# Results of the routed experts normalised one block per two iterations, the gate in the epsilon of the norm

## The chip, the cores and the metric

One core of a Trainium2 chip runs the whole program. The metric is the device time of one execution in microseconds (us), lower is better. Engines: PE (TensorE, matmul), DVE (VectorE), ACT (ScalarE), POOL (GpSimd) and SP (SyncE, which issues most DMAs). Each works through its own instructions in order and waits on semaphores for the others.

## The reference

Input x is 16 batches of 256 tokens with 128 features (4096 tokens). Four steps follow one another, each as x + layernorm(step(layernorm(x))), with layernorm (v - mean) / sqrt(var + 1e-5) over the features:

```python
x = x + ln(attention0(ln(x)))        # 16 heads of 8, with an output projection
x = x + ln(routed_experts(ln(x)))    # 8 experts, top 1: gate * (relu(x W1 + b1) W2 + b2)
x = x + ln(attention1(ln(x)))        # 16 heads of 8, causal, with biases
x = x + ln(two_experts_and_shared(ln(x)))
# the gate of a token is the softmax probability of the expert it goes to
```

The change concerns the layernorm after the routed experts, which the kernel works off inside the second (causal) attention.

## The kernel before, in words

The tokens lie in SBUF as `x`, 32 tiles of 128 tokens by 128 features. The stages are: first attention, routed experts (tokens sorted by expert, gathered in 39 tiles, computed, scattered back to DRAM as `routed_y`), second attention, last feed-forward.

**The attention as a pipeline.** `run_attention` (L556) runs iterations i = -4 to 16. In iteration i batch i is attended, batch i+1 has its row maxima folded, i+2 is scored, i+3 projected, i+4 normalised (`prepare`), and batch i-1 finished. Iterations -4 to 1 are written out, 2 to 9 are two turns of a hardware loop (`Fori`, L564) of four iterations each, 10 to 16 are written out again. In this text the iterations -4 to -1 are called the fill: in them PE has no batch to attend yet.

**Slots.** An iteration of the causal attention has 12 slots (0 to 11). In each, PE issues the transposed scores of the attended batch (`scores_T`, L1548), then the scores of the batch whose maxima are wanted (`scores`, L1532), with other steps at their own slots: the transposition of the normalised input at slot 0 (L1513), the projection of q and k at slot 2 (L1520), the transposition of the late half of the finishing batch at slot 3 (L1586), the projection of v at slot 6 (L1528), the transposition of the maxima at slot 9 (L1504). DVE's list (`iteration`, L1205) takes one row maximum a slot (`row_max`, L1155), and at their slots the split of the projected q and k (L1147, slot 3), the reciprocal and product of the late half (L1171, L1175, slot 4), the statistics and moments of the finishing batch (slots 5 and 6), v's bias (L1162, slot 6), and the statistics and moments of the next input (L1129 to L1139, slots 7 and 8). The scores use two PSUM banks (`S_BANKS`), so PE's scores of one slot wait for the row maximum of two slots before (L1537).

POOL's list (L805) is, in order: the split of q and k into three parts (L768 to L772), the split of the maxima (L781 to L787, after the maximum of slot 6), the norm of the next input (L756 to L761), the norm of the finishing batch (L794 to L803). SP sends q and k through DRAM into `q_stack` and `k_stack`, and the maxima of the next batch from `mT` into `q_stack` (L611); the first transposed scores of an iteration wait for the latter (L1554).

**The results of the routed experts.** SP loads them back in 8 blocks of four tiles (512 tokens, L680). A block k goes through these steps: ACT scales each tile by its tokens' gate (`gate_results`, L1042), DVE takes the statistics of four tiles (L1092), then the moments (four aggregations, then variance + epsilon at L1102 and the negated mean at L1103, two instructions of 128x4), POOL raises the variance to -1/2 (`route_post`, L741, seen as L739), DVE normalises the four tiles (L1117), POOL adds the block to x (`route_add`, L748). Batch b may be prepared once block b // 2 has been added (`x_routed`, L1393). Block 0 is done ahead of iteration -4. `RESULTS_IN` (L481) says in which iteration the others are done, and `RESULT_SLOTS` (L1121) behind which row maxima DVE's three steps stand: slots 2, 3 and 6 for the first block of an iteration, slots 4, 5 and 9 for a second one.

Of the kernel before, what the change touches and what calls it, by code (L numbers as in the profile page):

```python
# [7 lines left out]
ALU = mybir.AluOpType  # L8
# [3 lines left out]
P = 128  # L12
# [6 lines left out]
EPS = 1e-5  # L19
# [9 lines left out]
RING = 4  # L29
# [74 lines left out]
class RoutedSignals:  # L104


    def __init__(self, sem):
# [32 lines left out]
        self.gated = sem("r_gated")  # L140
# [11 lines left out]
        self.loaded = [sem(f"r_loaded{k}") for k in range(BLOCKS)]  # L152
# [125 lines left out]
def sandwich_kernel(nc, x_in, w_qkv0, w_o, b_o, r_w, r_b, fw1, fb1, fw2, fb2, w_qkv1, b_qkv1,  # L278
                    gate_w, ew1, eb1, ew2, eb2, sw1, sb1, sw2, sb2, out):
    with ExitStack() as ctx:  # L280
# [72 lines left out]
        gate = sb("gate", [P, TILES])[:]  # L353
# [127 lines left out]
        RESULTS_IN = {-3: (1,), -2: (2, 3), -1: (4, 5), 0: (6, 7)}  # L481
# [74 lines left out]
        def run_attention(eng, a, iteration, before=lambda i: None):  # L556
# [3 lines left out]
            for i in range(-4, 2):  # L560
                before(i)
                iteration(*attention_schedule(a, i, i), i)
# [11 lines left out]
        def _(sp):  # L574
# [32 lines left out]
            def attention(a):  # L607
# [35 lines left out]
                def iteration(prepare, project, find_max, fold_max, attend, finish, i=None):  # L643
# [35 lines left out]
            for k in range(BLOCKS):  # L679
                sp.dma_start(results[:, k * TPK:(k + 1) * TPK, :],  # L680
                             routed_y[k * BLOCK:(k + 1) * BLOCK, :].rearrange("(t p) d -> p t d", p=P)).then_inc(rt.loaded[k], 16)
# [23 lines left out]
        def _(pool):  # L705
# [35 lines left out]
            def route_post(k):  # L741
                pool.wait_ge(rt.post_ve, 2 * (k + 1))
                power(r_rstd[:, TPK * k:TPK * (k + 1)], r_ve[:, TPK * k:TPK * (k + 1)]).then_inc(rt.post_pow, 1)
# [6 lines left out]
            def attention(a, before=lambda i: None):  # L750
# [54 lines left out]
                def iteration(prepare, project, find_max, fold_max, attend, finish, i=None):  # L805
                    results_in = RESULTS_IN.get(i, ()) if a.causal else ()
# [6 lines left out]
                    for k in results_in[:1]:  # L813
                        route_post(k)
# [12 lines left out]
                    for k in results_in[1:]:  # L827
                        route_add(k)
# [99 lines left out]
        def _(act):  # L928
            def attention(a, before=lambda i: None):
# [47 lines left out]
                def iteration(prepare, project, find_max, fold_max, attend, finish, i=None):  # L977
# [70 lines left out]
            def neighbours(i):  # L1048
                if i == -4:
# [744 lines left out]
```

## Time and profile before

| | us |
|---|---|
| median of three runs | 989.12 (988.32 to 991.66) |
| the profiled execution | 986.74 |
| its span, first to last instruction | 984.7 |

Busy share of the span: PE 85%, DVE 56%, ACT 48%, POOL 46%. The mean granted clock of TensorE is 0.931 of full speed. The first attention ends near 345 us, the routed experts near 478, the fill of the second attention runs from there to 535.9, its iterations 0 to 16 from there to some 785, the last feed-forward to the end.

How to read it: the busy share is an average over stages with different limits, so each stage is read by itself, with the busy time by stretches, the waits by pair (who waited for whom), and the instructions in order of time. Starts are more reliable than ends for PE, whose ends are modelled. "issue" is time in which an engine waited for nothing that the profile shows.

### The profile page before, as it was taken

To read this page: it belongs to the slowest core of one execution; us is meant where nothing else is said; L and a number is where in the kernel's file an instruction comes from. 1 tells how busy PE (TensorE), PEld (TensorE's weight loads), DVE (VectorE), ACT (ScalarE), POOL (GpSimd) and SP (SyncE) were. 2 spreads that over 40 slices of the span, in tenths; PEclk is the share of its full clock that TensorE was granted. 3 is DMA by queue.
4 is the path that set the end of the run, shared out by engine and by line. 5 is a ranking of instruction groups with operands and counts; after the bars stand their busy time and mean duration, and the time that the engine had idled before them with its cause. 6 is when DMAs were issued, how large, how long until landed. Compare 5 with 4: busy or idle time off the path is not lost.

```text
span 984.7 us, 21640 instructions
## 1 busy us (share of the span) xinstructions
PE 840.7 (85%) x7074; PEld 558.3 (57%) x7074; DVE 555.8 (56%) x1631; ACT 470.9 (48%) x957; POOL 451.0 (46%) x647
## 2 busy tenths in 40 slices
PE   2459999999999527888248999999999999999995
PEld 1235555555555316777224566666666567777774
DVE  2447888888789373333257866666666532223321
ACT  1027767677766302333222555555555644444442
POOL 4224545454533216777355554545453443333440
PEclk9959999999999757999755999999999999999998
DMA  2676333333322024777633233333333000000000
GB/s 62 174 178 173 112 91 108 92 103 96 101 68 67 12 107 158 292 282 274 193 98 101 77 104 98 102 96 99 99 100 91 4 1 11 12 11 11 11 11 22
DMA packets 68524, 95.96 MB, mean 97 GB/s; under 512 B 8038, under 2 KB 55430, under 8 KB 63846
## 3 DMA queue, kind: packets, MB, share of 16 engines
q1 hardware_dynamic: 65958, 89.95, 29.5%
q0 software_dynamic: 2496, 5.12, 2.0%
q8 instruction: 39, 0.64, 0.3%
q14 instruction: 31, 0.25, 0.1%
HBM read 51.74 MB, written 19.33 MB: 72 GB/s over the span
## 4 chain that ended last, share of the span: by engine, by line
PE 66%; DVE 9%; POOL 9%; issue 6%; DMA 5%; SPq 3%; ACT 1%; POOLq 0%; DVEq 0%; ACTq 0%
PE banks L1576 12%; PE banks L1561 10%; PE banks L1543 10%; PE banks L1751 8%; PE banks L1742 7%; PE banks L1558 4%; PE banks L1520 3%; POOL routed_y L846 3%; PE banks L1540 3%; POOL work L839 3%; PE banks L1586 3%; DVE nmax L1155 2%; DMA q_stack<-qk_dram 2%; DMA work<-routed_x,token 1%; PE banks L1734 1%
## 5 line engine op out<-in xcount | busy, mean ns | idle before, releaser
L1155 DVE TENSOR_REDUCE nmax<-banks 128x2 f32<-128x512 f32 (+1 forms) x448 | 299.8, 686 | 135.5 <-PE banks L1543 132.5
L963 ACT ACTIVATE stage<-banks 128x512 f32<-128x512 f32 x448 | 261.6, 598 | 165.3 <-PE banks L1561 163.0
L1543 PE MATMUL banks<-k_stack,q_stack 72*128 72x256 bf16 (+1 forms) x1024 | 180.9, 271 | 25.1 <-DMA q_stack<-qk_dram 19.6
L1561 PE MATMUL banks<-q_stack,k_stack 75*128 75x256 bf16 (+1 forms) x1024 | 173.3, 262 | 0.0
L1576 PE MATMUL banks<-stage,v 128*32 128x256 f32 (+1 forms) x2048 | 149.9, 364 | 0.5 <-ACT work L970 0.3
L1543 PEld LDWEIGHTS banks<-k_stack,q_stack 72*128 72x128 bf16 x1024 | 91.9, 101 | 65.8 <-DVE nmax L1155 23.5
L1561 PEld LDWEIGHTS banks<-q_stack,k_stack 75*128 75x128 bf16 x1024 | 85.5, 98 | 64.2 <-ACT stage L963 33.8
L1751 PEld LDWEIGHTS banks<-late 128*128 128x128 f32 x768 | 98.9, 192 | 38.2 <-issue 38.2
L768 POOL TENSOR_TENSOR work<-work 128x512 f32<-128x512 f32 x32 | 37.0, 1156 | 161.9 <-DVE work L1147 161.9
L1065 ACT ACTIVATE late<-banks,late 128x512 f32<-128x512 f32 x96 | 66.0, 687 | 83.1 <-PE banks L1742 83.1
L1751 PE MATMUL banks<-late 128*128 128x128 f32 x768 | 99.8, 275 | 0.0
L1742 PE MATMUL banks<-late 128*128 128x512 f32 x192 | 95.9, 595 | 0.0
L1540 PE MATMUL banks<-mask_q,ident_bf 128*128 128x256 bf16 (+1 forms) x192 | 62.5, 326 | 8.5 <-DVE nmax L1155 7.2
L1576 PEld LDWEIGHTS banks<-stage,v 128*32 128x32 f32 x2048 | 40.3, 108 | 50.0 <-issue 32.3
L1558 PE MATMUL banks<-mask_k,ident_bf 128*128 128x256 bf16 (+1 forms) x192 | 61.1, 318 | 1.9 <-DMA q_stack<-mT 1.7
L1423 DVE TENSOR_TENSOR late<-banks,late 128x512 f32<-128x512 f32 x8 | 5.5, 692 | 89.8 <-PE banks L1751 89.8
L1370 DVE TENSOR_SCALAR work<-banks,late 128x128 f32<-128x128 f32 x78 | 23.8, 348 | 55.3 <-PE banks L1676 55.3
L794 POOL TENSOR_TENSOR post_rstd<-post_ve,neg_half 128x2 f32<-128x2 f32 x32 | 22.6, 707 | 59.7 <-DVE post_nmean L1203 59.7
L970 ACT ACTIVATE work<-banks 128x512 f32<-128x512 f32 x64 | 38.2, 597 | 22.0 <-PE banks L1576 20.5
L893 POOL TENSOR_TENSOR late<-late,neg_half 128x4 f32<-128x4 f32 x8 | 8.1, 1017 | 87.3 <-DVE late L1433 87.3
L839 POOL DMA_INDIRECT work<-routed_x,token x39 | 37.9, 971 | 20.3 <-issue 11.3
L846 POOL DMA_INDIRECT routed_y<-stage,owner x39 | 38.5, 987 | 16.2 <-issue 9.1
(199 smaller groups left out, 1267.7 us busy)
## 6 DMA issues: line engine op xcount, KB each, us to landing
late<-late SPq DMA_DIRECT2D x39, 578.0 KB
k_stack<-qk_dram SPq DMA_DIRECT2D x96, 192.0 KB
q_stack<-qk_dram SPq DMA_DIRECT2D x96, 192.0 KB
qk_dram<-work SPq DMA_DIRECT2D x64, 192.0 KB, 2.3
late<-L_ffn_W SPq DMA_DIRECT2D x16, 256.0 KB, 7.0
late<-routed_y SPq DMA_DIRECT2D x8, 256.0 KB, 5.3
out<-x SPq DMA_DIRECT2D x7, 256.0 KB, 2.3
routed_x<-xn SPq DMA_DIRECT2D x4, 256.0 KB, 2.3
```

What stands on the lines that cost most here:

```text
L839: pool.indirect_dma_start(s_x[:, ring, :], None, routed_x, bass.IndirectOffsetOnAxis(token[:, s:s + 1], 0))\
L846: pool.indirect_dma_start(routed_y, bass.IndirectOffsetOnAxis(owner[:, s:s + 1], 0), s_y[:, ring, :], None)\
L963: act.activation(probs[:, m % RING, j:j + heads, q0:SEQ], ps_st[:, a.bank(b, u, T_BANKS), 0:heads * (SEQ - q0)].rearrange("p (h q) -> p h ...
L1065: act.activation(f_h[:, u % 4, :], hidden_bank(u), ACT.Relu, bias=mb1[:, u // FC, u % FC:u % FC + 1])\
L1155: dve.tensor_reduce(nmax[:, b.pair, qt, h:h + heads], ps_s[:, a.bank(b, u, S_BANKS), :].rearrange("p (h k) -> p h k", h=heads), AX.X, ALU.max,
L1540: pe.matmul(bank[:, :, keys - P:keys], ident_bf[:], mask_q[:].unsqueeze(1).to_broadcast([P, heads, P]), start=True, stop=False, skip_group ...
L1543: last = pe.matmul(bank[:, h, :], q_stack[0:STACK, b.ring, h0 + h, qt * P:(qt + 1) * P], k_stack[0:STACK, b.ring, h0 + h, 0:keys], start=n ...
L1558: pe.matmul(bank[:, :, 0:P], ident_bf[:], mask_k[:].unsqueeze(1).to_broadcast([P, heads, P]), start=True, stop=False, skip_group_check=True)
L1561: last = pe.matmul(bank[:, h, :], k_stack[0:SHIFT + PARTS, b.ring, h0 + h, kt * P:(kt + 1) * P], q_stack[0:SHIFT + PARTS, b.ring, h0 + h, ...
L1576: last = pe.matmul(ps_o[VW * j:VW * (j + 1), quarter % 2, q0:SEQ], v[:, b.ring, kt, quarter * HPQ + j, :], probs[:, m % RING, j, q0:SEQ], ...
L1742: pe.matmul(hidden_bank(u), mw1[:, m, c * P:(c + 1) * P], f_xT[:, pair, m, :], start=True, stop=True)\
L1751: last = pe.matmul(y_bank(pair)[:, t, :], f_h[:, u % 4, t * P:(t + 1) * P], mw2[:, m, c, :], start=u == 0 and t == 0, stop=u == UNITS - 1, ...
```

## The change

The gate of a token scales its whole result row, and the row is normalised right after. With g the gate, (g y - g m) / sqrt(g² v + eps) = (y - m) / sqrt(v + eps / g²). The scaling (32 ACT instructions) and its semaphore go; the sort keeps eps / g² (`gate_eps`, with 1 / g the sum of the exponentials) in place of g, and the moments add it, tensor by tensor, in place of the constant. DVE's statistics wait for the load of the block, no longer for ACT.

The blocks are also spread: block 0 stays ahead of iteration -4 and block 1 in -3; block 2 is done in -1, block 3 in 1, and blocks 4 to 7 inside the hardware loop in iterations 3, 5, 7 and 9, always behind slots 2, 3 and 6, so that their tile numbers and counts there come from a register. Before, blocks 2 and 3 were done in -2, 4 and 5 in -1, 6 and 7 in 0.

```diff
-        self.loaded = [sem(f"r_loaded{k}") for k in range(BLOCKS)]
+        self.loaded = [sem(f"r_loaded{k}") for k in range(4)]
+        self.loaded_rest = sem("r_loaded_rest")
-        RESULTS_IN = {-3: (1,), -2: (2, 3), -1: (4, 5), 0: (6, 7)}
+        RESULTS_IN = {-3: (1, 1), -1: (2, 0), 1: (3, 1)}
...
             with eng.Fori(0, turns) as turn:
                 for j in range(RING):
-                    iteration(*attention_schedule(a, turn * RING + (2 + j), 2 + j))
+                    results_of = (turn * (RING // 2) + (4 + j // 2), j // 2) if a.causal and j % 2 else None
+                    iteration(*attention_schedule(a, turn * RING + (2 + j), 2 + j), None, results_of)
...  POOL, iteration
                     if project:
                         split_low(project)
-                    for k in results_in[:1]:
-                        route_post(k)
+                    if result is not None:
+                        route_post(result[0])
                     if fold_max:
                         split_max(fold_max)
-                    for k in results_in[1:]:
-                        route_post(k)
-                    for k in results_in[:1]:
-                        route_add(k)
+                    if result is not None:
+                        route_add(result[0])
                     if prepare:
                         pre_norm(prepare)
                     if finish:
                         post_norm(finish)
-                    for k in results_in[1:]:
-                        route_add(k)
...  ACT
-            def gate_results(k):
-                act.wait_ge(rt.loaded[k], 16)
-                for t in range(k * TPK, (k + 1) * TPK):
-                    act.activation(results[:, t, :], results[:, t, :], ACT.Copy, scale=gate[:, t:t + 1]).then_inc(rt.gated, 1)
...
-            attention(att[1], neighbours)
+            attention(att[1])
...  DVE
-                dve.tensor_scalar(r_ve[:, block], r_mv[:, pair, :, 1], EPS, None, ALU.add).then_inc(ready, 1)
+                if gated:
+                    dve.tensor_tensor(r_ve[:, block], r_mv[:, pair, :, 1], gate_eps[:, block], ALU.add).then_inc(ready, 1)
+                else:
+                    dve.tensor_scalar(r_ve[:, block], r_mv[:, pair, :, 1], EPS, None, ALU.add).then_inc(ready, 1)
                 dve.tensor_scalar(r_nmean[:, block], r_mv[:, pair, :, 0], -1.0, None, ALU.mult).then_inc(ready, 1)
...
-                dve.wait_ge(rt.gated, TPK * (k + 1))
-                block_stats(k, k % 2, results, rt.post_stats)
+                if isinstance(k, int):
+                    dve.wait_ge(rt.loaded[k], 16)
+                else:
+                    dve.wait_ge(rt.loaded_rest, 16 * (BLOCKS - 4))
+                block_stats(k, pair, results, rt.post_stats)
...
-                for t in range(k * TPK, (k + 1) * TPK):
-                    dve.tensor_scalar(results[:, t, :], results[:, t, :], r_nmean[:, t:t + 1], r_rstd[:, t:t + 1],
-                                      ALU.add, ALU.mult).then_inc(rt.post_norm, 1)
-            RESULT_SLOTS = ({2: route_post_stats, 3: route_post_moments, 6: route_post_norm},
-                            {4: route_post_stats, 5: route_post_moments, 9: route_post_norm})
+                for t in range(TPK):
+                    tile = bass.ds(k * TPK + t, 1)
+                    rows = results[:, tile, :].rearrange("p a d -> p (a d)")
+                    dve.tensor_scalar(rows, rows, r_nmean[:, tile], r_rstd[:, tile], ALU.add, ALU.mult).then_inc(rt.post_norm, 1)
+            RESULT_SLOTS = {2: route_post_stats, 3: route_post_moments, 6: route_post_norm}
...  the sort
-                dve.reciprocal(gate, r_sum).then_inc(rt.gates, 1)
+                dve.scalar_tensor_tensor(gate_eps, r_sum, EPS, r_sum, ALU.mult, ALU.mult).then_inc(rt.gates, 1)
```

## Rows read from the trace of the kernel before

**Rows 1.** Busy time by stretch, iterations 0, 1: start:end, length, engines, granted clock.

```profile
541.00:558.50 17.50, 16.15 (x167) 9.43 (x166) 16.00 (x50) 8.91 (x17) 10.31 (x14) 0.99 0.30 90
...
558.50:574.80 16.30, 16.30 (x174) 10.33 (x173) 11.18 (x30) 9.35 (x19) 8.32 (x14) 1.00 0.30 90
```

**Rows 2.** Waits by pair, 558.5 to 755 us: us in total, times, longest.

```profile
DVE nmax L1155 <- PE banks L1543: 60.0, 85, 1.5
```

**Rows 3.** In order of time, DVE, loop iteration: start, us, instruction, [idle before].

```profile
625.20 0.69 DVE L1155 TENSOR_REDUCE nmax<-banks 128x2 f32<-128x512 f32 x1 [1.46 <-PE banks L1543]
...
626.91 0.42 DVE L1147 CAST work<-work 128x512 bf16<-128x512 f32 x1
...
627.24 0.25 DVE L1171 RECIPROCAL o_rden<-banks 128x16 f32<-128x16 f32 x1
...
627.74 0.68 DVE L1155 TENSOR_REDUCE nmax<-banks 128x2 f32<-128x512 f32 x1
...
628.87 0.69 DVE L1155 TENSOR_REDUCE nmax<-banks 128x2 f32<-128x512 f32 x1 [0.46 <-PE banks L1543]
...
631.78 0.67 DVE L1155 TENSOR_REDUCE nmax<-banks 128x4 f32<-128x512 f32 x1
```

**Rows 4.** In order of time, PE, the same iteration: scores of slots 6, 9.

```profile
629.45 0.27 PE L1540 MATMUL banks<-mask_q,ident_bf 128*128 128x256 bf16 x1
...
633.23 0.39 PE L1540 MATMUL banks<-mask_q,ident_bf 128*128 128x512 bf16 x1
```

**Rows 5.** In order of time, ACT and DVE, block 0 ahead of iteration -4.

```profile
481.32 2.44 ACT L1046 ACTIVATE late<-late,gate 128x128 f32<-128x128 f32 x8 [7.51 <-DMA late<-routed_y]
...
482.63 0.87 DVE L1092 BATCH_NORM_STATS2 r_st<-late 128x6 f32<-128x128 f32 x4 [7.28 <-ACT late L1046]
```

**Rows 6.** Line 1046 (ACT's scaling): ns min/median/max, first and last start.

```profile
L1046 ACT ACTIVATE late<-late,gate x32: 386/392/401, 481.3 to 534.9; 128x128 f32<-128x128 f32 x32
```

**Rows 7.** In order of time, PE and POOL, iterations -2 to 0.

```profile
515.82 0.61 PE L1540 MATMUL banks<-mask_q,ident_bf 128*128 128x512 bf16 x1 [2.75 <-DVE nmax L1155]
...
519.65 0.39 PE L1540 MATMUL banks<-mask_q,ident_bf 128*128 128x256 bf16 x1 [0.51 <-DVE nmax L1155]
...
530.49 0.21 POOL L781 CAST nmax_parts<-nmax 128x32 bf16<-128x32 f32 x1 [0.42 <-DVE nmax L1155]
...
535.86 0.39 PE L1558 MATMUL banks<-mask_k,ident_bf 128*128 128x256 bf16 x1 [0.43 <-DMA q_stack<-mT]
```

**Rows 8.** Chain of waits, start, us: projections, a late transposition.

```profile
539.88 1.69 PE banks L1520 x4
...
558.50 0.92 PE banks L1520 x4
...
574.83 0.92 PE banks L1520 x4
...
625.50 0.44 PE banks L1586 x4
```

**Rows 9.** In order of time, DVE and PE, iteration 0 with blocks 6, 7.

```profile
543.92 0.42 DVE L1147 CAST work<-work 128x512 bf16<-128x512 f32 x1
...
545.58 0.68 DVE L1155 TENSOR_REDUCE nmax<-banks 128x2 f32<-128x512 f32 x1
...
549.03 1.10 DVE L1117 TENSOR_SCALAR late<-late,r_nmean,r_rstd 128x128 f32<-128x128 f32 x4
...
546.32 0.28 PE L1540 MATMUL banks<-mask_q,ident_bf 128*128 128x256 bf16 x1 [0.40 <-DVE nmax L1155]
```

**Rows 10.** Chain of waits (start, us), iteration 0: four statistics.

```profile
546.26 0.78 DVE r_st L1092 x4
```

**Rows 11.** In order of time, POOL and DVE, iteration -1, moments of block 4.

```profile
525.97 1.15 POOL L768 TENSOR_TENSOR work<-work 128x512 f32<-128x512 f32 x1 [5.57 <-DVE work L1147]
...
526.21 0.93 DVE L1102 TENSOR_SCALAR r_ve<-r_mv 128x4 f32<-128x4 f32 x1
```

**Rows 12.** In order of time, POOL, in the loop: a wait by register count.

```profile
620.94 0.72 POOL L803 TENSOR_TENSOR x<-x,o 128x256 f32 x1 [0.27 <-POOL o L799]
```

More of the change, by code:

```diff
@@ L352, in sandwich_kernel @@
         r_rstd = sb("r_rstd", [P, TILES])[:]
-        gate = sb("gate", [P, TILES])[:]
+        gate_eps = sb("gate_eps", [P, TILES])[:]
         sorting = Region(work.sb)
@@ L561, in run_attention @@
                 before(i)
-                iteration(*attention_schedule(a, i, i), i)
+                iteration(*attention_schedule(a, i, i), i, RESULTS_IN.get(i) if a.causal else None)
             turns = (BATCHES - 5) // RING
@@ L641, in stack, with iteration @@
                             .then_inc(sig.stacked, 16)
-                def iteration(prepare, project, find_max, fold_max, attend, finish, i=None):
+                def iteration(prepare, project, find_max, fold_max, attend, finish, i=None, result=None):
                     if i == BATCHES - 2 and not a.causal:
@@ L680, in _ @@
                 sp.dma_start(results[:, k * TPK:(k + 1) * TPK, :],
-                             routed_y[k * BLOCK:(k + 1) * BLOCK, :].rearrange("(t p) d -> p t d", p=P)).then_inc(rt.loaded[k], 16)
+                             routed_y[k * BLOCK:(k + 1) * BLOCK, :].rearrange("(t p) d -> p t d", p=P))\
+                    .then_inc(rt.loaded[k] if k < 4 else rt.loaded_rest, 16)
             after(sp, rt.y_sb, SLOT_TILES)
@@ L803, in post_norm, with iteration @@
                     pool.tensor_tensor(xs, xs, t[:, q], ALU.add).then_inc(sig.x_out, 1)
-                def iteration(prepare, project, find_max, fold_max, attend, finish, i=None):
-                    results_in = RESULTS_IN.get(i, ()) if a.causal else ()
+                def iteration(prepare, project, find_max, fold_max, attend, finish, i=None, result=None):
                     routes = {} if a.causal else {13: ((), (0, 1)), 14: ((2,), (3, 4)), 15: ((5, 6), ())}
@@ L975, in onT_out, with iteration @@
                     act.activation(onT[:], ps_shared[a.shared["on"]][:, 0:SEQ], ACT.Copy).then_inc(sig.onT_sb, 1)
-                def iteration(prepare, project, find_max, fold_max, attend, finish, i=None):
+                def iteration(prepare, project, find_max, fold_max, attend, finish, i=None, result=None):
                     for slot in range(a.slots):
@@ L1093, in block_stats, with block_moments @@
                         .then_inc(stats, 1)
-            def block_moments(k, pair, stats, aggregated, ready):
+            def block_moments(k, pair, stats, aggregated, ready, gated=False):
                 wait_alone(dve, stats, TPK * (k + 1), consts)
@@ L1203, in post_moments, with iteration @@
                     dve.tensor_scalar(post_nmean[:, q, :], post_mv[:, q, :, 0], -1.0, None, ALU.mult).then_inc(sig.post_ve, 1)
-                def iteration(prepare, project, find_max, fold_max, attend, finish, i=None):
+                def iteration(prepare, project, find_max, fold_max, attend, finish, i=None, result=None):
                     for slot in range(a.slots):
@@ L1233, in iteration @@
                                     step(steps[i, slot])
-                        for k, steps in zip(RESULTS_IN.get(i, ()) if a.causal else (), RESULT_SLOTS):
-                            if slot in steps:
-                                steps[slot](k)
+                        if result is not None and slot in RESULT_SLOTS:
+                            RESULT_SLOTS[slot](*result)
                 run_attention(dve, a, iteration, before)
@@ L1601, in project_out, with iteration @@
                     last.then_inc(sig.y_ps, 1)
-                def iteration(prepare, project, find_max, fold_max, attend, finish, i=None):
+                def iteration(prepare, project, find_max, fold_max, attend, finish, i=None, result=None):
                     if finish:
```

26 lines of the change are left out of this document (10 added, 16 removed).

## The prediction

> **What bounds the kernel now.** Read the busy time by stretches first, for the second attention's iterations. In iteration 1 PE is busy 16.30 of 16.30 us at the full clock, DVE 11.18; in iteration 0, which carries two result blocks, PE is busy 16.15 of 17.50 [rows 1]. So from iteration 1 on PE sets the pace, and any wait of PE there is lost for good. The waits by pair then show how the others stand to it: from 558.5 to 755 us DVE waited 60.0 us for PE's scores, 85 times, about 5 us in each of twelve iterations [rows 2]. That sounds like room for the 14 DVE instructions of a block. But the room lies in pieces, and what counts is one deadline: the scores have two banks, so the scores of slot s can't start before the row maximum of slot s-2 has been read. Read next the instructions in order of time on DVE [rows 3] and PE [rows 4] for one iteration of the loop, the one that starts near 620.7: between slots 2 and 7 DVE waits seldom and little. Ahead of iteration 0, in the fill, PE is not the bound: there a chain runs from the loaded results through DVE and POOL to the normalised input, and on to scores, maxima and the small DMA that opens iteration 0 [rows 5, 7].
>
> **What leaves the fill.** (a) Block 0. ACT scales its four tiles from 481.32, and DVE's statistics start at 482.63, when the fourth is done: 1.31 us on the chain, since nothing else is ready then [rows 5]. DVE can now start when the load lands: gain 1.3. The 32 scalings are 12.5 us of ACT (32 x 0.392) [rows 6], but the other 28 lie ahead of their use beside idle time, so the rest gains nothing. What is late next is the load itself, which is not changed.
> (b) Iterations -2 and -1. Blocks 2 and 3 leave -2 and blocks 4 and 5 leave -1, while block 2 enters -1, in the slots of block 4. PE waits 2.75 us in -2 for a maximum that DVE gives late, behind block 2's norm and both blocks' moments, and 0.51 at the start of -1, behind block 3's norm. In -1, POOL's split of the maxima waits 0.42 for the last maximum, which stands behind block 5's statistics and moments; the power of the remaining block is what POOL does then, so no more than this wait goes [rows 7]. These lie one after the other on the way to the DMA that opens iteration 0 at 535.86 [rows 7]: 2.75 + 0.51 + 0.42 = 3.7. Least 2.75, the first alone; most 3.7 and 0.8 more, if TensorE's clock rises earlier with the gap closed: the projection of iteration 0, at 1.2 GHz, took 1.69 against 0.92 at 2.4 GHz [rows 8], and one such projection stands behind the gap.
> (c) Iteration 0 loses two blocks and gets none. From its projection to the next it takes 558.50 - 539.88 = 18.62 against 16.33 for iteration 1. Of these 2.29 us 0.77 is the low clock of that projection, and iteration 0 does without one transposition of 0.44 that iteration 1 has, so the blocks cost 2.29 - 0.77 + 0.44 = 1.96 [rows 8]. Gain 1.9; least 1.35, PE's idle time there [rows 1].
> Sum of the gains: 1.3 + 3.7 + 1.9 = 6.9 us (5.4 to 7.7).
>
> **What enters the steady iterations.** Blocks 3 to 7 now lie in iterations 1, 3, 5, 7 and 9, one each, with the DVE steps behind the maxima of slots 2, 3 and 6. A DVE instruction starts about 0.08 before the end of the one ahead (626.91 + 0.42 - 627.24) [rows 3], so starts are compared.
> Slot 2: the maximum starts at 625.20 and frees DVE 0.61 later, at 625.81; four statistics take 0.78 [rows 10]; the maximum of slot 3 starts at 626.59, and the split of the projection at 627.20 instead of 626.91.
> Slot 3: in iteration 0, from that split to the next maximum with the moments between, 545.58 - 543.92 = 1.66 passed [rows 9]; in the loop the next instruction starts 0.33 behind it [rows 3]. So the reciprocal of the late half starts at 627.20 + 1.66 = 628.86, 1.62 late, and the maximum of slot 4 at 627.74 + 1.62 = 629.36. It ends 0.69 later, and PE starts 0.05 after that (546.32 against 545.58 + 0.69 in iteration 0 [rows 9]): the scores of slot 6 at 630.10 instead of 629.45 [rows 4]. PE loses 0.65.
> Slot 6: from the maximum of slot 4 to that of slot 7 take 4.04 us, with 0.52 of them DVE's wait ahead of slot 5 (628.87 - 627.74 - 0.61) [rows 3]; that wait is used up, and four norms come in at 1.03 (1.10 less the overlap [rows 9]): 4.04 - 0.52 + 1.03 = 4.55, so 633.91. Its end plus 0.05 lets the scores of slot 9 start at 634.65 instead of 633.23 [rows 4]: 1.42 late in all, the 0.65 among them. From there DVE catches up, and PE keeps the loss. Price of a block: 1.42; five: 7.1.
> Bounds: below, half of what two blocks left idle on PE in iteration 0, 1.35 / 2 = 0.68 each [rows 1], 3.4 in all. Above: in the four blocks inside the loop three DVE waits go by a count in a register; the nearest row is POOL's such wait, 0.27 [rows 12], so up to 0.8 more a block and 7.1 + 3.2 = 10.3. I take 7.1, nearest to iteration 0, where the same instructions stood.
> Part of the 1.66 is a hold: the small DVE instruction at 526.21 took 0.93, to 527.14, and POOL's large subtraction ran from 525.97 to 527.12 [rows 11]. In the new form the first of the two small instructions takes two tensors; the second is unchanged and would meet the same hold. The Trainium skill (SBUF — State Buffer, Who interferes with whom) says why: VectorE in a two-port mode, or with two SBUF inputs against a GpSimd read, shares a port pair with GpSimd, and whoever comes second is blocked to the end; the trace agrees (527.14 against 527.12). By it the hold stays; without it a block would cost about 0.85 less and the five 2.9.
>
> **What costs nothing.** The product that replaces the reciprocal of the gate stands at the end of the sort, where POOL's gathers lead. SP issues the same eight loads; the last four share a semaphore, and are first needed in iteration 3. On POOL the power stands ahead of the split of the maxima, the add ahead of the next input's norm, which PE needs at the next slot 0: iteration 0 carried two of each with POOL busy 10.31 of 17.50 [rows 1]. If that cover fails, PE waits at slot 0, inside the upper bound. The adds are finished an iteration before the batches that read them are prepared.
>
> **Sum.** 7.1 - 6.9 = +0.2 us. The profiled execution took 986.74 (span 984.7, 2.04 around it), 2.38 under the median of the runs; so it would become 986.9, and the median 989.3.
>
> **The rivals.** R1, faster: DVE's room covers more in the loop than I count, and a block costs PE 0.68 as in iteration 0's idle time: 3.4 - 6.9 = -3.5, 985.6. For it speak the 5 us of waits in each iteration [rows 2]; against it that iteration 0 had no finishing batch, whose two statistics, moments and reciprocal now share the same slots.
> R2, slower: register counts and addresses make DVE's steps in the loop longer, 0.8 a block in four blocks, all ahead of slot 9: 10.3 - 6.9 = +3.4, 992.5. It decides once DVE is behind PE at slot 4, which by my count it is. Against it: other DVE instructions in the loop that work by register keep the spacing they have outside it.
> R3, slower: TensorE's clock falls at the new waits. In the fill the low level held from 535.86 [rows 7] to the end of the projection at 541.57 [rows 8], 5.7 us, of which half, 2.9, was lost; five falls cost 14, so 1003. Against it: iteration 0 idled 1.35 us and its clock stayed at 0.99 [rows 1]. The Trainium skill (TensorE: Matmul & The Clock Gate, Part 1) has the clock halved after idle time and given back by activity; that rule speaks against new waits in a full stretch, and no wait of iteration 0 bears it out.
>
> **How the numbers follow.** Forecast, both sides nearly cancelling: 0.57; R1 0.25; R2 0.14; R3 0.04. A measurement can tell some 0.3%, 3 us, so the forecast is no change, R1 faster, R2 and R3 slower: 0.25, 0.57, 0.18. Range: 989.1 - 7.7 + 3.4 = 984.8 to 989.1 - 5.4 + 10.3 = 994.0; it holds R1 and R2 and leaves R3 out.
>
> **What would show it.** Of (a): statistics of block 0 right behind the load. Of (b): no wait of 2.75 in iteration -2, and iteration 0 opening some 5 us earlier. Of (c): 1.9 less from projection to projection. Of the price: iterations 1, 3, 5, 7 and 9 at 17.75, the even ones at 16.33, with PE waits at slots 6 and 9 only. Odd iterations at 17.0 would be R1, at 18.5 R2, a clock below 1.00 between 560 and 720 R3. I am wrong if the loop's odd iterations come out near 16.4, or if the fill gives back less than 5 us.

## The result, and the profile after

| | before | after |
|---|---|---|
| median, 20 runs each (us) | 988.05 (984.64 to 992.17) | 983.45 (981.22 to 988.99) |
| ratio of after to before | | 0.9953, 95% interval 0.9938 to 0.9969 |
| the profiled execution | 986.74 | 983.29 |
| its span | 984.7 | 981.5 |
| load of block 0 to projection of iteration -3 | 14.14 | 12.87 |
| iterations -3 to 0, projection to projection | 65.90 | 58.81 |
| iterations 1 to 9 | 147.21 | 152.63 |
| iterations 10 and 11 | 32.41 | 32.39 |

The changed kernel is faster by 0.47% (0.31 to 0.62%), some 4.6 us. "No change" was forecast, and 983.45 lies 1.4 us below the range. The forecast stood on a median of three runs, 989.12; the 20 runs give 988.05, so 1.1 of the 5.9 us between 989.3 and 983.45 belong to that base. The lower four rows are differences of starts in the two traces; an iteration is counted from its projection of q and k to the next. They add up to 259.66 before and 256.70 after: 2.96 us less, where the sum had +0.2. The fill gave back more than was forecast and the steady iterations cost less.

Of the 4.6 us, 2.96 lie in this stretch. The other parts of the two profiled executions, which the change leaves nearly alone, differ both ways: 1.89 less ahead of the load, 1.65 more behind iteration 11. The profiled execution of before is also 1.3 us under its median, that of after 0.2. None of this is shown to come from the change: in the traces below the load starts between 476.41 (after) and 484.32 (experiment 1), and at 483.73 in experiment 6, whose program is the changed kernel's up to there. So this stretch decides below; what is left of the median's difference, about 1.6 us, isn't settled.

Iterations 0 and 1 and a long stretch of the loop, after (busy time by stretch, columns as in [rows 1]):

```profile
532.00:548.00 16.00, 16.00 (x169) 10.15 (x168) 10.13 (x23) 9.17 (x18) 5.74 (x10) 0.98 0.32 92
548.00:565.40 17.40, 16.43 (x176) 10.45 (x174) 13.99 (x45) 9.40 (x19) 10.53 (x16) 1.00 0.35 100
560.00:720.00 160.00, 155.76 (x1637) 99.36 (x1637) 116.52 (x335) 90.78 (x172) 87.53 (x141) 1.00 0.33 98
```

Iteration 0 is full now, where 1.35 us were idle [rows 1]. Iteration 1 has the idle time instead, 17.40 - 16.43 = 0.97, and the clock stays at 1.00.

One loop iteration with a block on PE, after (in order of time, as [rows 4]; scores are L1529, transposed scores L1547, the projection L1509, the transposition of the maxima L1493):

```profile
615.79 1.08 PE L1509 MATMUL banks<-xnT,wqkv 128*128 128x256 f32 x4
...
622.11 0.28 PE L1529 MATMUL banks<-mask_q,ident_bf 128*128 128x256 bf16 x1 [0.45 <-DVE nmax L1145]
...
625.66 0.30 PE L1493 MATMUL banks<-ident_bf,nmax_parts 128*64 128x128 bf16 x2
...
626.48 0.39 PE L1529 MATMUL banks<-mask_q,ident_bf 128*128 128x512 bf16 x1 [0.52 <-DVE nmax L1145]
...
629.72 0.28 PE L1529 MATMUL banks<-mask_q,ident_bf 128*128 128x256 bf16 x1
...
630.05 0.27 PE L1547 MATMUL banks<-mask_k,ident_bf 128*128 128x256 bf16 x1
```

The two waits stand at slots 6 and 9, as forecast. The projection of the same iteration before:

```profile
623.75 1.08 PE L1520 MATMUL banks<-xnT,wqkv 128*128 128x256 f32 x4
```

So the scores of [rows 4] stood 5.70 and 9.48 behind it; after, it is 6.32 and 10.69: 0.62 and 1.21 late. Yet the iteration takes 17.38 against 16.36, only 1.02 more. The last two lines of the changed kernel's view show where the rest comes back: from the scores of slot 11 to the transposed scores of the next slot 0 it takes 0.33 (in before 0.53, shown with experiment 7).

The same iteration on DVE and POOL, after (in order of time, as [rows 3] and [rows 11]):

```profile
617.85 0.86 DVE L1074 BATCH_NORM_STATS2 r_st<-late 128x6 f32 x4
...
619.55 0.38 DVE L1081 BATCH_NORM_AGGREGATE r_mv<-r_st 128x2 f32<-128x6 f32 x4
...
619.72 1.15 POOL L770 TENSOR_TENSOR work<-work 128x512 f32<-128x512 f32 x1 [5.94 <-DVE work L1137]
...
620.08 0.81 DVE L1085 TENSOR_TENSOR r_ve<-r_mv,gate_eps 128x4 f32 x1
...
621.37 1.28 DVE L1145 TENSOR_REDUCE nmax<-banks 128x2 f32<-128x512 f32 x2
...
624.34 1.10 DVE L1109 TENSOR_SCALAR late<-late,r_nmean,r_rstd  x4
...
625.75 0.67 DVE L1145 TENSOR_REDUCE nmax<-banks 128x4 f32<-128x512 f32 x1
```

The small instruction at 620.08 ends at 620.89, with POOL's subtraction (619.72 + 1.15 = 620.87): the hold is there, now on an instruction with two tensors. The Trainium skill (SBUF — State Buffer, Who interferes with whom) has whichever comes second on the shared port pair blocked to the end of the other; the trace agrees.

The fill on PE, after (in order of time, as [rows 7]):

```profile
502.88 2.08 PE L1509 MATMUL banks<-xnT,wqkv 128*128 128x256 f32 x4 [0.47 <-ACT xnT L935]
...
514.47 1.64 PE L1509 MATMUL banks<-xnT,wqkv 128*128 128x256 f32 x4
...
531.96 1.48 PE L1509 MATMUL banks<-xnT,wqkv 128*128 128x256 f32 x4
```

The wait of 2.75 [rows 7] is gone, and so are the 0.51 and 0.42. The projections at the head of iterations -1 and 0 took 1.91 and 1.90 in this view before; now 1.64 and 1.48, since the granted clock rose inside them (it is 0.58 in the stretch from 514 to 516 and 0.81 from 532 to 534). Not every wait shrank: in iteration -1 PE waits 1.48 us for POOL's split of the maxima (at 524.39), where it waited 0.71 before (at 532.13). Busy time around the first, after and then before (columns as in [rows 1]):

```profile
512.00:514.00 2.00, 2.00 (x11) 1.30 (x10) 1.33 (x2) 0.38 (x1) 0.61 (x1) 0.50 0.25 53
514.00:516.00 2.00, 2.00 (x9) 1.51 (x7) 1.33 (x2) 0.00 (x0) 0.00 (x0) 0.58 0.57 176
516.00:518.00 2.00, 1.27 (x10) 0.65 (x8) 1.53 (x6) 0.84 (x2) 0.00 (x0) 1.00 0.49 164
```

```profile
514.00:516.00 2.00, 0.18 (x1) 0.13 (x2) 1.97 (x10) 0.00 (x0) 1.68 (x2) 0.50 0.50 142
...
522.00:524.00 2.00, 2.00 (x8) 1.00 (x7) 0.50 (x1) 0.84 (x2) 0.00 (x0) 0.50 0.41 127
524.00:526.00 2.00, 0.99 (x8) 0.57 (x8) 2.00 (x10) 0.00 (x0) 0.03 (x1) 0.94 0.00 0
```

After, PE was busy without a break ahead of the rise. Before, it stood nearly idle from 514 to 516, and the clock rose only in the stretch from 524, behind the projection that would have gained by it.

### The profile page after: what moved, and what is told of

Its sections match the earlier page's. It is cut to its first block, busy times and chain, and to the rows that moved or that the text cites. A ratio compares the mean times of both kernels' runs of the same rounds, so it can differ in the third digit from the quotient of the medians.

```text
span 981.5 us, 21665 instructions
## 1 busy us (share of the span) xinstructions
PE 839.3 (86%) x7074; PEld 559.0 (57%) x7074; DVE 555.2 (57%) x1631; ACT 461.3 (47%) x925; POOL 450.6 (46%) x647
## 4 chain that ended last, share of the span: by engine, by line
PE 63%; DVE 9%; POOL 8%; DMA 8%; issue 6%; SPq 4%; ACT 1%; POOLq 0%; DVEq 0%; ACTq 0%
PE banks L1565 11%; PE banks L1550 9%; PE banks L1532 9%; PE banks L1740 8%; PE banks L1731 8%; PE banks L1547 3%; DMA q_stack<-qk_dram 3%; PE banks L1509 3%; PE banks L1529 3%; PE banks L1575 2%; POOL routed_y L843 2%; DVE nmax L1145 2%; POOL work L836 2%; DMA work<-routed_x,token 2%; PE banks L1665 1%
## 5 line engine op out<-in xcount | busy, mean ns | idle before, releaser
L1529 PE MATMUL banks<-mask_q,ident_bf 128*128 128x256 bf16 (+1 forms) x192 | 61.8, 322 | 9.9 <-DVE nmax L1145 8.3
L1547 PE MATMUL banks<-mask_k,ident_bf 128*128 128x256 bf16 (+1 forms) x192 | 61.1, 318 | 1.6 <-DMA q_stack<-mT 1.4
```

The lines of the kernel that those rows point to most:

```text
L1529: pe.matmul(bank[:, :, keys - P:keys], ident_bf[:], mask_q[:].unsqueeze(1).to_broadcast([P, heads, P]), start=True, stop=False, skip_group ...
L1547: pe.matmul(bank[:, :, 0:P], ident_bf[:], mask_k[:].unsqueeze(1).to_broadcast([P, heads, P]), start=True, stop=False, skip_group_check=True)
```

## The experiments

Starts of projections in each trace, in us. "Load" is from the load's issue to the projection of iteration -3, "fill" iterations -3 to 0, "odd" and "even" the means of iterations 3, 5, 7, 9 and of 2, 4, 6, 8. Ratios are to the kernel before, run beside each.

| kernel | median | ratio (95%) | load | fill | odd | even |
|---|---|---|---|---|---|---|
| before | 988.05 | | 14.14 | 65.90 | 16.36 | 16.37 |
| after | 983.45 | 0.9953 (0.9938 to 0.9969) | 12.87 | 58.81 | 17.38 | 16.43 |
| 1 gate alone | 986.29 | 0.9963 (0.9940 to 0.9986) | 12.62 | 66.34 | 16.33 | 16.37 |
| 2 move alone | 986.39 | 0.9969 (0.9952 to 0.9986) | 14.09 | 59.94 | 17.39 | 16.42 |
| 3 no loop blocks | 980.05 | 0.9909 (0.9877 to 0.9941) | 12.50 | 58.86 | 16.34 | 16.38 |
| 4 written out | 983.84 | 0.9962 (0.9932 to 0.9991) | 12.96 | 59.02 | 17.38 | 16.25 |
| 5 no hold | 984.27 | 0.9969 (0.9943 to 0.9994) | 12.62 | 58.72 | 17.35 | 16.43 |
| 6 gaps | 979.57 | 0.9897 (0.9869 to 0.9925) | 12.80 | 57.56 | 16.37 | 16.39 |
| 7 maxima a slot earlier, on before | 985.75 | 0.9968 (0.9947 to 0.9989) | 14.16 | 65.97 | 16.17 | 16.17 |
| 8 both 6 and 7 | 975.83 | 0.9880 (0.9848 to 0.9912) | 12.80 | 58.22 | 16.17 | 16.17 |
| 9 moments early | 979.14 | 0.9897 (0.9865 to 0.9928) | 12.69 | 57.70 | 16.46 | 16.43 |
| 10 norm late, power first | 985.99 | 0.9986 (0.9965 to 1.0007) | 12.86 | 61.44 | 17.09 | 16.37 |
| 11 norm late alone | 982.75 | 0.9950 (0.9923 to 0.9977) | 12.82 | 58.70 | 16.98 | 16.40 |

**1. The gate alone**: the epsilon algebra on the kernel before, blocks in their old places.

```diff
...
-                dve.tensor_scalar(r_ve[:, block], r_mv[:, pair, :, 1], EPS, None, ALU.add).then_inc(ready, 1)
+                if gated:
+                    dve.tensor_tensor(r_ve[:, block], r_mv[:, pair, :, 1], gate_eps[:, block], ALU.add).then_inc(ready, 1)
...
-                dve.wait_ge(rt.gated, TPK * (k + 1))
+                dve.wait_ge(rt.loaded[k], 16)
...
```

> Only the gate's way into the norm is changed: blocks stay in the iterations of the kernel before (two each in -2, -1 and 0), ACT scales nothing, the moments add eps / g squared. Theory M (the gain comes from moving five blocks out of the fill and iteration 0; the algebra gives only ACT's first scaling, 1.3 us): 1.3 us below the kernel before, statistics of block 0 right behind the load, iterations -2, -1 and 0 as before at 14.9, 18.8 and 18.7 from projection to projection. Theory A (the algebra carries the gain, because 32 scalings leave ACT): about 4 us below, with iteration -1 and 0 shorter.

Block 0's statistics stand right behind the load (in order of time, this kernel, as [rows 5]):

```profile
487.10 0.87 DVE L1076 BATCH_NORM_STATS2 r_st<-late 128x6 f32<-128x128 f32 x4 [5.71 <-DMA late<-routed_y]
```

The load's stretch fell by 1.52, the fill rose by 0.44, the loop stayed: in all 1.3 us by the trace, as theory M had it. The 28 other scalings did lie beside idle time.

**2. The move alone**: blocks in the places of the change, ACT's scaling kept in iterations -4 to 0.

```diff
-        RESULTS_IN = {-3: (1,), -2: (2, 3), -1: (4, 5), 0: (6, 7)}
+        RESULTS_IN = {-3: (1, 1), -1: (2, 0), 1: (3, 1)}
...
-                dve.wait_ge(rt.gated, TPK * (k + 1))
+                dve.wait_ge(rt.gated, TPK * (k + 1) if isinstance(k, int) else TILES)
```

> Only the places of the blocks are changed: as in the changed kernel one block per two iterations, but ACT still scales all tiles, in the iterations -4 to 0 where it did before. Theory M: 3.3 us below the kernel before (the changed kernel plus 1.3), iterations -2, -1 and 0 at 11.6, 17.5 and 16.1, iterations 1, 3, 5, 7, 9 at 17.4. Theory A: no more than 1 us from the kernel before.

Iterations -2 to 0 fell from 52.31 to 46.35, by 5.96, where (b) and (c) had 5.6; the odd iterations rose as in the changed kernel. The clock rose later than there, behind the projection of iteration -1 (order of time, then busy time by stretch):

```profile
516.25 1.91 PE L1516 MATMUL banks<-xnT,wqkv 128*128 128x256 f32 x4
...
534.35 2.02 PE L1516 MATMUL banks<-xnT,wqkv 128*128 128x256 f32 x4
```

```profile
518.00:520.00 2.00, 1.85 (x10) 1.00 (x8) 1.16 (x4) 0.84 (x2) 0.00 (x0) 0.52 0.49 135
520.00:522.00 2.00, 1.19 (x9) 0.74 (x7) 1.97 (x9) 0.00 (x0) 0.68 (x1) 1.00 0.50 168
```

These two projections took 1.91 and 2.02, in the changed kernel 1.64 and 1.48. Its iterations -2 to 0 take 45.21, 1.14 less than here: -2 is 0.44 longer there (11.59 against 11.15), -1 and 0 are 0.61 and 0.97 shorter. So the two parts together gain 2.96 in the stretch, where each alone gains 1.26 and 0.60, and theory M's 3.3 for this run missed. Why the clock rises later in this trace isn't shown.

**3. Without the blocks in the loop**: the changed kernel with blocks 4 to 7 left out, so that half of the tokens go without the results of the routed experts.

```diff
-                    results_of = (turn * (RING // 2) + (4 + j // 2), j // 2) if a.causal and j % 2 else None
+                    results_of = (turn * (RING // 2) + (4 + j // 2), j // 2) if a.causal and j % 2 and False else None
...
-                dve.wait_ge(rt.x_out, b.x + 1)
+                dve.wait_ge(rt.x_out, b.x + 1 if isinstance(b.x, int) and b.x < 8 else 8)
```

> The changed kernel without the work of blocks 4 to 7, so tokens 2048 to 4095 don't get their routed results (left out on purpose: it prices four blocks in the loop). Price 1.04 a block (as the trace of the changed kernel shows it): 4.2 us below the changed kernel, some 979, and odd iterations 3 to 9 at 16.35 with a wait for the maxima's DMA at slot 0. Price 1.42 (as predicted): 5.7 us below. If the lost time were caught up elsewhere: under 2 us below.

The odd iterations of the loop are back at 16.34; iteration 1, with block 3, stays at 17.39. A block costs 1.04 (17.38 - 16.34), nearly all in its own iteration: the even ones differ by 0.05.

**4. The loop written out**: iterations 2 to 9 with constant tile numbers and counts.

```diff
+            if a.causal:
+                for i in range(2, 2 + RING * turns):
+                    before(i)
+                    iteration(*attention_schedule(a, i, i), i, (4 + (i - 2) // 2, (i - 2) // 2 % 2) if i % 2 else None)
...
+                return
...
-                if isinstance(k, int):
+                if isinstance(k, int) and k < 4:
```

> The changed kernel with iterations 2 to 9 of the second attention written out, so that tile numbers and counts of blocks 4 to 7 are constants. Rival R2 (registers make DVE's steps longer in the loop): odd iterations 3, 5, 7, 9 at 17.0 or less against 17.38, and 1.5 us or more below the changed kernel. Theory M (registers cost nothing here): odd iterations at 17.35 to 17.4, the same time within 1.5 us.

The odd iterations are unchanged to the hundredth, 17.38: in the changed kernel, counts and addresses from a register cost a block nothing. The hold covers what they cost, as experiment 10 shows. The even ones are 0.18 shorter, and that lies at slot 0: from the scores of slot 11 to the transposed scores of slot 0 they take 0.40 in the mean, in the changed kernel 0.59.

The fill is the same program as in the changed kernel and takes 59.02 against 58.81. But its iterations -2, -1 and 0 take 11.27, 17.80 and 16.36 (there 11.59, 17.49 and 16.13), and the projections of -1 and 0 1.91 and 1.65 (there 1.64 and 1.48). So one and the same program can miss the clock's rise with the projection of -1 or meet it, and the length of the fill hardly moves with that.

**5. The hold avoided**: statistics and moments together behind slot 2, POOL's power ahead of its split of q and k.

```diff
-            RESULT_SLOTS = {2: route_post_stats, 3: route_post_moments, 6: route_post_norm}
+            def route_post_both(k, pair):
+                route_post_stats(k, pair)
+                route_post_moments(k, pair)
+
+            RESULT_SLOTS = {2: route_post_both, 6: route_post_norm}
...  POOL
+                    if result is not None:
+                        route_post(result[0])
                     if project:
                         split_low(project)
-                    if result is not None:
-                        route_post(result[0])
```

> The changed kernel with the moments of a block right behind its statistics at slot 2, when POOL stands idle, and POOL's power ahead of its split of q and k; norms stay at slot 6. If the price of a block comes from the hold of the small instructions behind POOL's subtraction (theory H): no PE wait at slot 6, some 0.7 at slot 9 of which slot 0 gives back 0.2, odd iterations at 16.8 to 16.9 instead of 17.38, 2.5 us less over five blocks; the fill gains 2 to 3 us more, since the power leaves POOL's chain there: 977 to 978. If the price is DVE's plain work of 14 instructions (rival W), odd iterations stay within 0.2 of 17.38 and only the fill's part shows.

That missed: odd iterations at 17.35, and the fill at 58.72, 0.1 and not 2 to 3 us below the changed kernel. In order of time, this kernel, DVE and PE:

```profile
616.97 1.08 PE L1513 MATMUL banks<-xnT,wqkv 128*128 128x256 f32 x4
...
619.03 0.86 DVE L1074 BATCH_NORM_STATS2 r_st<-late 128x6 f32 x4
...
620.52 0.16 DVE L1085 TENSOR_TENSOR r_ve<-r_mv,gate_eps 128x4 f32 x1
...
620.75 0.69 DVE L1149 TENSOR_REDUCE nmax<-banks 128x2 f32<-128x512 f32 x1
...
622.92 0.28 PE L1533 MATMUL banks<-mask_q,ident_bf 128*128 128x256 bf16 x1
...
624.63 0.53 DVE L1196 TENSOR_SCALAR post_ve<-post_mv 128x2 f32<-128x2 f32 x1
...
627.62 0.39 PE L1533 MATMUL banks<-mask_q,ident_bf 128*128 128x512 bf16 x1 [0.81 <-DVE nmax L1149]
```

The instruction that was held took 0.16 instead of 0.81, and no wait is listed at slot 6. Its scores still start 0.25 late (622.92 - 616.97 = 5.95 against 5.70), where it was 0.62. But a hold came up on the finishing batch's moments (624.63), behind POOL's later split, and the wait at slot 9 grew from 0.52 to 0.81: its scores are 10.65 behind the projection, 1.17 late, where it was 1.21. Lateness that isn't used up at one deadline turns up at the next.

**6. The steps in DVE's gaps**: statistics and moments together (as in 5) behind slot 1, the norm behind slot 9, POOL's power first and its add last.

```diff
-            RESULT_SLOTS = {2: route_post_stats, 3: route_post_moments, 6: route_post_norm}
+            RESULT_SLOTS = {1: route_post_both, 9: route_post_norm}
```

> The changed kernel with DVE's steps where it waits longest for PE in a full iteration: statistics and moments behind slot 1 (it waits 1.46 us there, the steps take 1.37), norms behind slot 9 (waits 1.19, the steps take 1.03 to 1.4); POOL's power first, its add last. Theory D (what costs is a late row maximum at one of two deadlines, not DVE's work): odd iterations at 16.35 to 16.5, no PE wait at slots 6 and 9, five blocks for under 1 us instead of 5.2, the fill some 4 us shorter: 973 to 975. Rival W (work as such costs): odd iterations above 17.

The same work, and a block costs nothing: odd 16.37, even 16.39. The part on the fill missed: 57.56 is 1.25 and not 4 us less than in the changed kernel, so the time is 979.57 where 973 to 975 was expected. Busy time from 560 to 720, this kernel:

```profile
560.00:720.00 160.00, 159.65 (x1683) 101.32 (x1680) 120.45 (x354) 93.43 (x178) 91.64 (x147) 1.00 0.33 100
```

DVE is busier than in the changed kernel (120.45 against 116.52, as more iterations fit into the stretch), and PE is idle 0.35 instead of 4.24. What a block cost was the place of its steps on DVE and POOL, not its work; experiments 9 to 11 take the places apart.

**7. The maxima transposed a slot earlier, on the kernel before**

```diff
-            at = {"xn": 0, "qk": 2, "o_late": 3, "v": 6, "max": 9, "o_early": 10}
+            at = {"xn": 0, "qk": 2, "o_late": 3, "v": 6, "max": 8, "o_early": 10}
```

> The kernel before, with one change: PE transposes the maxima of the next batch in slot 8 instead of 9 of the second attention, so that their DMA is sent earlier. Theory S (each full iteration hides a wait of 0.2 us at slot 0 for that DMA, and a late iteration gets it back): iterations 1 to 9 at 16.1 to 16.2 instead of 16.34, some 2 us below the kernel before. Rival F (PE is simply full there): 16.3 to 16.4, or longer by a wait for POOL's split at slot 8, and the same time.

Every full iteration became 0.2 shorter. Scores of slot 11 and transposed scores of slot 0, in order of time, in the kernel before and then in this one:

```profile
636.47 0.27 PE L1540 MATMUL banks<-mask_q,ident_bf 128*128 128x256 bf16 x1
...
637.00 0.28 PE L1558 MATMUL banks<-mask_k,ident_bf 128*128 128x256 bf16 x1
```

```profile
636.26 0.27 PE L1540 MATMUL banks<-mask_q,ident_bf 128*128 128x256 bf16 x1
...
636.59 0.27 PE L1558 MATMUL banks<-mask_k,ident_bf 128*128 128x256 bf16 x1
```

0.53 against 0.33: the kernel before waited some 0.2 at slot 0 of each full iteration for the transfer of the maxima, although its row has no idle time and PE was put down as busy 159.77 of 160 us.

**8. Both**: experiment 6's places and the transposition at slot 8, on the changed kernel.

> Both together on the changed kernel: steps in DVE's gaps and the maxima transposed in slot 8. Theories D and S: the time of the run with the gaps alone less some 2 us, 971 to 973, odd and even iterations all at 16.1 to 16.3. Rival F: no less than with the gaps alone.

All iterations from 1 to 9 take 16.17 to 16.18, with the blocks in them. 975.83 us, above the 971 to 973 expected, is the best version: 1.2% (0.88 to 1.52%) below the kernel before.

**9. Moments early, norm in its place**: experiment 6 with the norm behind slot 6.

```diff
-            RESULT_SLOTS = {1: route_post_both, 9: route_post_norm}
+            RESULT_SLOTS = {1: route_post_both, 6: route_post_norm}
```

> The changed kernel with the block's statistics and moments behind the maximum of slot 1 (ahead of POOL's large subtraction), but the norm still behind slot 6; POOL's power ahead of its split of q and k, its add last. Only the second delay of the block is kept. Theory P (only a row maximum that misses its deadline costs anything): without the late moments the maximum of slot 4 is on time; four norms then put the maximum of slot 7 some 0.4 to 0.5 us late, and the scores of slot 9 have that much room, since in the kernel before that maximum started at 631.78 and with 0.67 and 0.05 was done at 632.50, 0.73 ahead of the scores at 633.23. So no PE wait at slots 6 or 9, odd iterations of the loop at 16.35, price 0. Rival Q (each step has a price of its own, and the two add up): the norm keeps its share, 1.04 - 0.45 = 0.6, odd iterations at 16.9 with a PE wait at slot 9.

Odd iterations at 16.46: the norm alone costs 0.1. In order of time, this kernel, the projection and slot 9:

```profile
619.80 1.08 PE L1513 MATMUL banks<-xnT,wqkv 128*128 128x256 f32 x4
...
629.58 0.39 PE L1533 MATMUL banks<-mask_q,ident_bf 128*128 128x512 bf16 x1 [0.22 <-DVE nmax L1149]
```

The scores of slot 9 are 9.78 behind the projection, late by 0.30, and 0.2 of it came back by the end. Theory P missed this wait but not by much in the price; Q, with 16.9, falls.

**10. Norm late, power first**: experiment 6 with statistics and moments behind slots 2 and 3.

```diff
-            RESULT_SLOTS = {1: route_post_both, 9: route_post_norm}
+            RESULT_SLOTS = {2: route_post_stats, 3: route_post_moments, 9: route_post_norm}
```

> The changed kernel with statistics behind slot 2 and moments behind slot 3, as there, but the norm behind slot 9; POOL's power ahead of its split of q and k, its add last. Only the first delay of the block is kept. Theory P: the scores of slot 6 are 0.62 us late as in the changed kernel, those of slot 9 start without a further wait, and the 0.2 us that the wait for the maxima's transfer at slot 0 takes in a full iteration is given back: price 0.62 - 0.2 = 0.4, odd iterations at 16.8. Rival Q: half of the price, 0.5, odd iterations at 16.85, with waits at both slots; rival T (moments late by the held step are the whole cost): 17.35.

All three missed: 17.09, with no wait at slot 6. In order of time, DVE, POOL, PE and ACT, this kernel, first two lines of iteration 1, then a loop iteration:

```profile
556.11 0.37 DVE L1081 BATCH_NORM_AGGREGATE r_mv<-r_st 128x2 f32<-128x6 f32 x4
...
556.67 0.25 DVE L1165 RECIPROCAL o_rden<-banks 128x16 f32<-128x16 f32 x1
...
622.75 0.37 DVE L1081 BATCH_NORM_AGGREGATE r_mv<-r_st 128x2 f32<-128x6 f32 x4
...
623.27 0.16 DVE L1085 TENSOR_TENSOR r_ve<-r_mv,gate_eps 128x4 f32 x1
...
623.50 0.26 DVE L1165 RECIPROCAL o_rden<-banks 128x16 f32<-128x16 f32 x1
...
623.76 1.02 POOL L741 TENSOR_TENSOR r_rstd<-r_ve,neg_half 128x4 f32 x1 [6.62 <-DVE r_nmean L1088]
...
624.75 1.16 POOL L770 TENSOR_TENSOR work<-work 128x512 f32<-128x512 f32 x1
...
629.15 0.30 PE L1497 MATMUL banks<-ident_bf,nmax_parts 128*64 128x128 bf16 x2 [0.78 <-POOL nmax_parts L789]
...
629.57 0.38 ACT L930 ACTIVATE mT<-banks 64x256 bf16<-64x256 f32 x1 [0.49 <-PE banks L1497]
```

With the power first, POOL's subtraction starts behind the moments, and nothing is held (0.16). The scores of slot 6 are then on time (5.75 behind the projection), with the moments where the change has them: the hold is what makes slot 6 late. But POOL's splits now wait for DVE's moments, and the transposition of the maxima waits 0.78 for POOL. Slot 0 has no wait all the same: ACT, which copies the transposed maxima to `mT` for the transfer, was free by then and started 0.42 behind the transposition, in the kernel before 0.68 (633.68 - 633.00).

With nothing held, the loop does show a price of registers: from the aggregations to the reciprocal the moments take 0.75, in iteration 1, which is written out, 0.56. Iteration 1 takes 16.80 against 17.09 (in experiment 5, 17.06 against 17.35). In the changed kernel both take 17.38, since there the held instruction ends with POOL's subtraction either way.

The edit had mixed two things, so experiment 11 followed.

**11. The norm late alone**: the changed kernel with POOL's power left where it is, its add last.

```diff
-            RESULT_SLOTS = {2: route_post_stats, 3: route_post_moments, 6: route_post_norm}
+            RESULT_SLOTS = {2: route_post_stats, 3: route_post_moments, 9: route_post_norm}
```

> The changed kernel with one edit of order: the norm of a block behind slot 9 instead of slot 6, so POOL's add comes last; statistics, moments and POOL's power stay in the places of the change, the held small instruction with them. Theory P (what costs is a row maximum past its deadline): the scores of slot 6 late by 0.62 as in the changed kernel; from there DVE has that much more time to the deadline of slot 9, so no wait there; 0.2 of it comes back at slot 0, where the transfer of the maxima is no longer waited for: price 0.42, odd iterations of the loop at 16.77. Rival Q (the norm costs nothing, the late moments are the whole price): 17.38 as in the changed kernel, with a wait at slot 9. Rival Q2 (only the sum of DVE's work counts): 17.38 too, with waits in other slots.

In order of time, DVE and PE, this kernel:

```profile
616.18 1.08 PE L1509 MATMUL banks<-xnT,wqkv 128*128 128x256 f32 x4
...
620.47 0.81 DVE L1085 TENSOR_TENSOR r_ve<-r_mv,gate_eps 128x4 f32 x1
...
622.50 0.28 PE L1529 MATMUL banks<-mask_q,ident_bf 128*128 128x256 bf16 x1 [0.45 <-DVE nmax L1145]
...
629.52 0.27 PE L1529 MATMUL banks<-mask_q,ident_bf 128*128 128x256 bf16 x1
...
630.03 0.28 PE L1547 MATMUL banks<-mask_k,ident_bf 128*128 128x256 bf16 x1
```

The scores of slot 6 stand 6.32 behind the projection, late by the same 0.62; slot 9 has no wait. Theory P got that right and the price wrong: 0.62 and not 0.42, since at slot 0 the distance of the kernel before is back (630.03 - 629.52 = 0.51). The wait at slot 6 lies ahead of the transposition of the maxima and shifts their transfer along: from that transposition to slot 0 it takes 3.98 here (from 626.05) and 4.00 in the kernel before (633.00 to 637.00). The wait at slot 9 lies behind it, so the transfer gains that time: 4.39 in the changed kernel (625.66 to 630.05). Together: 0.62 at slot 6, 0.59 more at slot 9 (1.21 - 0.62), less 0.2 at slot 0, make the 1.02 of the changed kernel.

## Why the prediction was wrong, point by point

- **What bounds the kernel**: right, PE from iteration 1 on, with DVE's row maxima as deadlines. Experiment 6 shows how much of the price hung on those deadlines: all but 0.13 us over iterations 1 to 9 (147.34 against 147.21).
- **(a), 1.3**: 1.27 measured; 1.52 with the gate alone.
- **(b) and (c), 5.6**: the failed step of the fill is their size. 7.09 measured. Iteration -2 gave 3.28, as said (2.75 + 0.51). Iteration -1 gave 1.28 for 0.42: the wait of 0.42 went, but 0.60 came ahead of POOL's split of q and k (5.07 behind the projection before, 4.47 after; the clock in the projection is 0.27 of it) and 0.27 inside its split of the maxima (1.59 before, 1.32 after), two terms that the sum put at nothing. Iteration 0 gave 2.54 for 1.9. The earlier clock was named as "0.8 more" and not taken; in the projections of -1 and 0 it makes 0.27 + 0.42 = 0.7 in this trace, nearly half of the 1.5 by which the fill was off. That the closed gap brings it isn't shown: in experiments 2 and 4 the gap was closed as well, and the projection of -1 took 1.91 as before. In experiment 4 these projections gave only 0.25, and the fill still 6.88.
- **The price, 1.42 a block**: the failed step of the loop is slot 9 and what follows it. The odd iterations take 17.38 and not 17.75: 1.02 a block in its iteration, 5.42 over iterations 1 to 9 instead of 7.1. Slot 6 was right: 0.62 for 0.65. Slot 9 came 1.21 late instead of 1.42, with 4.38 between the maxima of slots 4 and 7 (625.75 - 621.37) where the sum had 4.55. Of this 0.17, 0.11 is the spacing from the finishing batch's statistics to the maximum of slot 6: 0.50 in before, 0.39 here. In before that maximum (629.98) started 0.53 behind the start of its scores (629.45 [rows 4]), the distance that also stands where a wait for PE is listed (615.09 - 614.56, after); so a short wait was in the sum that no row named. And "PE keeps the loss" was wrong by 0.2, which came back at slot 0: the kernel before had a wait there that I took for work, since its stretches were listed as full.
- **The bounds**: the interval of the sum held the price (5.4 within 3.4 to 10.3) and the fill (7.09 + 1.27 = 8.36) was above its 7.7. Both errors, 1.5 and 1.7, make the kernel faster than forecast, and they are the 3.2 us between +0.2 and -2.96.
- **The hold**: there as said, 0.81 on the first of the two small instructions. That a block "would cost about 0.85 less" without it didn't follow: experiment 5 removed it and the price stayed, because slot 9 then collected the lateness (1.17 against 1.21).
- **R1**, faster: its time, 985.6, lay nearest, with the right sign but not the right mechanism; odd iterations at 17.0 did not come.
- **R2** (registers): falls with experiment 4, though not because registers are free: they make the moments 0.19 longer (experiment 10), and the hold covers that. **R3** (the clock falls): falls; 1.00 from 560 to 720 with waits of 0.45 and 0.52 in each odd iteration. The Trainium skill (TensorE: Matmul & The Clock Gate, Part 1) has a clock that falls after idle time; waits this short did not bring that about here.

## What to carry to other kernels

Work of an engine that isn't the bound costs what its place makes late: list the deadlines that the bounding engine has on it, and put the work behind the last one or where a wait is being served anyway. Follow a delay to the end of the iteration: one that lies ahead of a small transfer carries it along unless an engine on the transfer's way has room (experiments 11 and 10), one behind it may come back. A step that is shown to cost nothing may only be covered by another: take away the cover before calling it free (experiments 4 and 10). A stretch that is listed as full can still hide a wait, so compare starts of the same pair of instructions in two iterations before calling the bound work.

## What was not expected of the hardware

- A wait of 0.2 us per iteration on a transfer had no idle time in its row: 0.53 between two starts against 0.33 (experiment 7). In the changed kernel, ahead of the iteration shown, such a wait of 0.37 (0.70 between the starts) is listed as 0.20: the modelled end of the last matmul covers the rest.
- Dependent small DVE steps cost more when they stand together: from the statistics to the next of DVE's other work, 1.72 us with the moments right behind (619.03 to 620.75 in experiment 5), 1.53 with a maximum and a split between (0.78 + 0.75 in experiment 10). Nothing was held in either.
- The same moments take 0.19 us longer in the hardware loop, with addresses and counts from a register, than written out (0.75 against 0.56, experiment 10).
- TensorE's clock rose some 8 us earlier in the trace of the changed kernel (inside the stretch from 514, against the one from 524), while its iteration -2 started only 3.15 us earlier (502.88 against 506.03). In experiment 2, with the gap closed as well, it rose 14.8 us behind the start of iteration -2, in the changed kernel 12.8; why isn't shown.
